# Last stage taken into the steps of the second edge pass, with a chunk's sums packed over three PSUM banks

## What was changed

Five things are changed. The last stage works on 60 chunks of 500 rows, on 125 partitions, and is cut into stages that stand in the step lists of the second edge pass; a node chunk starts some steps after the edge chunks that can still add to its columns (`node_steps`), so that with 60 chunks one starts in step 13, and one in every step from 35 to 80. The row means are taken off by a matmul with a centring matrix (`center`, identity less 1/128) and the first variance comes from squares on ScalarE, so the first round of statistics on VectorE is gone; the gamma product moves from GpSimd to VectorE, and the roots are made with Ln and Exp. The gate is made of Exp on ScalarE and an add and a reciprocal on VectorE in place of Sigmoid. The sums of one chunk lie packed over three PSUM banks, are released as a whole, and are added by VectorE in step k + 4, first in its step; before, one bank held a tile, and the add came last in step k + 3. The held sums of the first pass are packed over three banks in the same way. Buffers change in number: four to three for gathered rows in the first pass, three to two for maps and windows in the second.

```diff
...
+NODE_SLOTS = 3
+MID_SLOTS = 2
+LOAD_AHEAD = 3
+STORE_LAG = 3
 X1_LAG = 4
 PICKS = 5
 ROW_SLOTS = 6
-ROW_SLOTS0 = 4
+ROW_SLOTS0 = 3
 MAP_SLOTS0 = 2
-HELD_BANKS = 3
+HELD_BANK = 5
+SUM_BANK = 3
+ATT_BANK = 6
+MAP_SLOTS1 = 2
+DRAIN = 5
...
+def released(c, chunks):
+    return min(chunks, 1 + math.ceil(math.sqrt(chunks * (c + 1))))
+def node_steps(chunks):
+    at, steps = -1, {}
+    for c in range(chunks):
+        at = max(at + 1, released(c, chunks) + DRAIN - 1)
+        steps[at] = c
+    return steps
+def att_places(chunks, nodes):
+    place, before = {}, {}
+    last = {}
+    for s in sorted(nodes):
+        c = nodes[s]
+        place[c] = ATT_BANK + c % 2 if s < chunks + DRAIN else c % 8
+        before[c] = last.get(place[c], -1)
+        last[place[c]] = c
+    return place, before
+def interleaved(chunks, nodes, *stages):
+    for s in range(0, max(nodes) + STORE_LAG + 1):
+        for of, lag, fn in stages:
+            k = s - lag if of == "edge" else nodes.get(s - lag, -1)
+            if 0 <= k < chunks:
+                fn(k, k % ESLOTS, k // ESLOTS)
...
+def bank_pieces(tile, bank):
+    at, end = bank * 512 + tile % TPC * blocks(tile // TPC) * P, 0
+    n = blocks(tile // TPC) * P
+    cuts = [0] + [c for c in range(P, n, P) if (at + c) % 512 == 0] + [n]
+    return at, n, list(zip(cuts, cuts[1:]))
...
             def l1_loads(narrow):
                 if narrow:
-                    straight(EC, ESLOTS, (0, map_load(L1)))
+                    interleaved(EC, NODES_NARROW, ("edge", 0, map_load(L1)), ("node", -LOAD_AHEAD, x1_load), ("node", STORE_LAG, out_store))
...
+            def add_beta(c, u, i):
+                pool.wait_ge(x1_loaded[u], loads_done(i))
+                if c >= NODE_SLOTS:
+                    pool.wait_ge(n2["s"], c - NODE_SLOTS + 1)
+                pool.tensor_tensor(fxb[u], fx[u], be1_row[:, :].unsqueeze(1).to_broadcast([ROWS, TPC, D]), ALU.add).then_inc(n2["xb"], 1)
+            def gather1(k, u, i):
+                if k >= ROW_SLOTS:
+                    pool.wait_ge(summed, TPC * (k - ROW_SLOTS + 1))
+                    pool.nop(nofuse=True)
+                direct_gather(x1_dram, rows1, k, k % ROW_SLOTS, L1["gathered"][k % ROW_SLOTS])
             def l1_pool(narrow):
                 if narrow:
-                    direct_pass1()
-                    pool.wait_ge(added, ET)
+                    interleaved(EC, NODES_NARROW, ("edge", 0, gather1), ("node", 0, add_beta))
...
             def hold(k, u, i):
-                B = blocks(k)
                 pe.wait_ge(L0["y_rows"], k + 1)
+                if k:
+                    pe.wait_ge(held, TPC * k)
                 for t in range(TPC):
                     tile = k * TPC + t
-                    bank, at, free = held_place(tile)
+                    at, _, pieces = bank_pieces(tile, HELD_BANK)
                     pe.wait_ge(ends_marked, tile + 1)
-                    if at == 0 and free > 0:
-                        pe.wait_ge(held, free)
-                    pe.matmul(banks[bank][:, at:at + B * P], ends0[k % 2][0:ROWS, t, :], pick0[tile % PICKS][:, 0:B * P],
-                              start=True, stop=True).then_inc(held_summed, 1)
+                    for a, b in pieces:
+                        mm = pe.matmul(psum[:, at + a:at + b], ends0[k % 2][0:ROWS, t, :], pick0[tile % PICKS][:, a:b], start=True, stop=True)
+                    mm.then_inc(held_summed, 1)
...
             def sum_rows(k, u, i):
-                B = blocks(k)
+                if k:
+                    pe.wait_ge(added, TPC * k)
                 for t in range(TPC):
-                    pe.wait_ge(picked, k * TPC + t + 1)
-                    if later(k, 1):
-                        pe.wait_ge(added, (k - 1) * TPC + t + 1)
-                    pe.matmul(banks[4 + t][:, 0:B * P], rows1[k % ROW_SLOTS][0:ROWS, t, :], pick1[(k * TPC + t) % PICKS][:, 0:B * P],
-                              start=True, stop=True).then_inc(summed, 1)
+                    tile = k * TPC + t
+                    at, _, pieces = bank_pieces(tile, SUM_BANK)
+                    pe.wait_ge(picked, tile + 1)
+                    for a, b in pieces:
+                        mm = pe.matmul(psum[:, at + a:at + b], rows1[k % ROW_SLOTS][0:ROWS, t, :], pick1[tile % PICKS][:, a:b], start=True, stop=True)
+                    mm.then_inc(summed, 1)
...
+            def attend(place, before, c, u, i):
+                pe.wait_ge(x1_loaded[u], loads_done(i))
+                if before[c] >= 0:
+                    pe.wait_ge(n2["t"], before[c] + 1)
+                bank = banks[place[c]]
+                pe.matmul(bank[0:ROWS, 0:TPC * D], ident[0:ROWS, 0:ROWS], fx[u].rearrange("p j f -> p (j f)"), start=True, stop=False)
+                for j in range(TPC):
+                    mm = pe.matmul(bank[0:ROWS, j * D:(j + 1) * D], node_table[:, c * CHUNK + j * ROWS:c * CHUNK + (j + 1) * ROWS], center[:, :],
+                                   start=False, stop=(j == TPC - 1))
+                mm.then_inc(n2["att"], 1)
+            def attend_narrow(c, u, i):
+                pe.wait_ge(added, TPC * released(c, EC))
+                attend(*att_places(EC, NODES_NARROW), c, u, i)
...
             def l1_pe(narrow):
                 if narrow:
-                    straight(EC, ESLOTS, (2, hidden_rows), (1, turn_rows(L1, rows1)), (1, expand(L1)), (2, logit_rows), (3, sum_rows))
-                    pe.wait_ge(added, ET)
+                    interleaved(EC, NODES_NARROW, ("edge", 2, hidden_rows), ("edge", 1, turn_rows(L1, rows1)),
+                                ("edge", 1, expand(L1)), ("node", 0, attend_narrow), ("edge", 2, logit_rows), ("edge", 3, sum_rows))
...
-                    bank, at, free = held_place(tile)
-                    if at == 0:
-                        act.wait_ge(held_summed, tile + 4 // B)
+                    at, n, _ = bank_pieces(tile, HELD_BANK)
+                    if t == 0:
+                        act.wait_ge(held_summed, TPC * (k + 1))
                     if tile:
                         act.wait_ge(held, tile)
-                    act.copy(node_table[:, bass.ds(first, B * P)], banks[bank][:, at:at + B * P]).then_inc(held, 1)
+                    act.copy(node_table[:, bass.ds(first, n)], psum[:, at:at + n]).then_inc(held, 1)
...
-                act.activation(gate1[0:ROWS, u, :], banks[3][0:ROWS, 0:TPC], ACT.Sigmoid, bias=b2_col[0:ROWS, :]).then_inc(L1["weight"], 1)
+                act.activation(gate1[0:ROWS, u, :], banks[2][0:ROWS, CHUNK:CHUNK + TPC], ACT.Exp, bias=nb2_col[0:ROWS, :], scale=-1.0).then_inc(L1["weight"], 1)
+            def squares(nodes):
+                place, _ = att_places(EC, nodes)
+                return lambda c, u, i: square_rows(banks[place[c]], c, u, i)
+            def square_rows(bank, c, u, i):
+                act.wait_ge(n2["att"], c + 1)
+                if c >= NODE_SLOTS:
+                    act.wait_ge(n2["rsA"], c - NODE_SLOTS + 1)
+                if c >= MID_SLOTS:
+                    act.wait_ge(n2["out"], c - MID_SLOTS + 1)
+                for j in range(TPC):
+                    last = act.activation(ft[c % MID_SLOTS][:, j, :], bank[0:ROWS, j * D:(j + 1) * D], ACT.Square, accum_out=ssqA[:, u, j:j + 1])
+                last.then_inc(n2["squared"], 1)
+            def inverse_a(c, u, i):
+                act.wait_ge(n2["squared"], c + 1)
+                if c >= NODE_SLOTS:
+                    act.wait_ge(n2["t"], c - NODE_SLOTS + 1)
+                act.activation(rsA1[:, u, :], ssqA[:, u, :], ACT.Ln, bias=eps_sum[:, :]).then_inc(n2["logA"], 1)
+                act.wait_ge(n2["logA"], c + 1)
+                act.activation(rsA1[:, u, :], rsA1[:, u, :], ACT.Exp, scale=-0.5).then_inc(n2["rsA"], 1)
+            def inverse_b(c, u, i):
+                act.wait_ge(n2["mvB"], c + 1)
+                if c >= NODE_SLOTS:
+                    act.wait_ge(n2["out"], c - NODE_SLOTS + 1)
+                act.activation(rsB[:, u, :], mvB[:, u, :, 1:2].rearrange("p j o -> p (j o)"), ACT.Ln, bias=eps_row[:, :]).then_inc(n2["logB"], 1)
+                act.wait_ge(n2["logB"], c + 1)
+                act.activation(rsB[:, u, :], rsB[:, u, :], ACT.Exp, scale=-0.5).then_inc(n2["rsB"], 1)
+            def norm_out(c, u, i):
+                act.wait_ge(n2["mbB"], c + 1)
+                if c >= NODE_SLOTS:
+                    act.wait_ge(out_stored[u], 16 * i)
+                for j in range(TPC):
+                    last = act.activation(fo[u][:, j, :], ft[c % MID_SLOTS][:, j, :], ACT.Identity, bias=mbB[:, u, j:j + 1], scale=rsB[:, u, j:j + 1])
+                last.then_inc(n2["out"], 1)
             def l1_act(narrow):
                 if narrow:
-                    straight(EC, ESLOTS, (2, relu_rows), (1, copy_in(L1, xsT1, xdT1, L1["product"], True)), (2, sigmoid_rows))
```

(118 more changed lines are left out.)

118 lines of the change are left out of this document (45 added, 73 removed).

## What the kernel has to compute

```python
def _L0_gnn_ref(h, snorm_n, W_fc, gamma, beta, src, dst):
    z = h @ W_fc.T
    z_src = z[src]
    e = z_src * z[dst]
    m = segment_max(e, dst); ex = exp(e - m[dst])
    alpha = ex / segment_sum(ex, dst)[dst]
    hout = segment_sum(alpha * z_src, dst) * snorm_n
    hout = (hout - mean(hout, axis=0)) * rsqrt(var(hout, axis=0) + EPS) * gamma + beta
    return elu(hout)

def _L1_gnn_ref(x, edge_index, W1, b1, W2, b2, gamma, beta):
    src, tgt = edge_index
    h = relu(concatenate([x[src], x[tgt]], axis=1) @ W1 + b1)
    w = sigmoid(h @ W2 + b2)[:, 0]
    agg = segment_sum(w[:, None] * x[src], tgt)
    return layernorm(x + agg) * gamma + beta

x = layernorm(x + _L0_gnn_ref(x, ...))
x = layernorm(x + _L1_gnn_ref(x, ...))
```

## Where the time went without the edit

| what | value |
|---|---|
| times of three runs | 1560.16, 1560.77, 1566.74 us (median 1560.77) |
| the profiled execution: its time, its span | 1562.33 us, 1559.7 us |
| PE busy | 1036.3 us (66%) |
| DVE busy | 1274.6 us (82%) |
| ACT busy | 925.9 us (59%) |
| POOL busy | 921.7 us (59%) |
| mean DMA rate | 123 GB/s |

### Profiler output for the unedited kernel

The page is one execution under the profiler, slowest core; times in us unless marked ns, Lnnn a source line. Parts: engine busy times, 40 slices in busy tenths (PEclk is TensorE's granted clock), DMA queues, the critical chain, the costliest instruction groups (busy, mean ns, idle before and its releaser), DMA issues. The chain is left out here.

```text
span 1559.7 us, 24004 instructions
## 1 busy us (share of the span) xinstructions
PE 1036.3 (66%) x5378; PEld 767.1 (49%) x5378; DVE 1274.6 (82%) x3713; ACT 925.9 (59%) x2037; POOL 921.7 (59%) x693
## 2 busy tenths in 40 slices
PE   3667678888888820233332888899999986656661
PEld 2444456666656510122221566688887754434441
DVE  2999999999999869899997344566667659999998
ACT  8777777777777720488885333333322216777777
POOL 5887777677766000354443778788786416566653
PEclk9898998998999965555555899999999998788776
DMA  4443354444544147465655444555555502444443
GB/s 103 102 104 93 100 129 121 114 128 128 137 134 135 51 135 214 103 155 149 154 148 142 122 108 104 143 145 144 144 165 151 156 18 69 119 114 112 114 119 92
DMA packets 266387, 191.88 MB, mean 123 GB/s; under 512 B 44664, under 2 KB 252649, under 8 KB 266249
## 3 DMA queue, kind: packets, MB, share of 16 engines
q1 hardware_dynamic: 227849, 159.08, 38.1%
q0 software_dynamic: 38400, 31.28, 8.4%
HBM read 158.84 MB, written 30.90 MB: 122 GB/s over the span
## 5 line engine op out<-in xcount | busy, mean ns | idle before, releaser
L521 POOL DMA_INDIRECT arena<-in_x,idx_all x240 | 360.6, 1503 | 140.1 <-issue 76.4
L521 POOL DMA_INDIRECT arena<-x_scratch,idx_all x240 | 294.6, 1227 | 102.0 <-issue 83.1
L623 PE MATMUL psum<-arena 128*128 128x125 f32 x1776 | 220.7, 277 | 0.2 <-DMA arena<-in_x 0.2
L564 POOL TENSOR_TENSOR arena<-arena 128x600 f32<-128x600 f32 x50 | 72.4, 1449 | 236.5 <-ACT arena L900 236.5
L623 PEld LDWEIGHTS psum<-arena 128*128 128x128 f32 x1776 | 210.4, 194 | 0.8 <-issue 0.8
L681 PE MATMUL psum<-arena 125*128 125x256 f32 (+2 forms) x480 | 134.7, 427 | 112.5 <-ACT arena L811 97.6
L715 PE MATMUL psum<-ident,arena 128*120 128x128 f32 x250 | 66.1, 430 | 214.6 <-POOL arena L564 214.6
L1217 DVE TENSOR_SCALAR arena<-iota_f,rel_col,gate 125x256 f32<-125x256 f32 (+2 forms) x240 | 95.1, 462 | 133.6 <-ACT gate L937 128.7
L715 PEld LDWEIGHTS psum<-ident,arena 128*120 128x120 f32 x250 | 45.8, 213 | 235.1 <-POOL arena L564 213.2
L681 PEld LDWEIGHTS psum<-arena 125*128 125x128 f32 x480 | 85.5, 213 | 145.3 <-ACT arena L811 107.2
L932 ACT ACTIVATE arena<-psum,cols 128x500 f32<-128x500 f32 x60 | 40.6, 677 | 187.1 <-PE psum L737 187.1
(11 more groups left out here) (119 smaller groups left out, 2654.3 us busy)
## 6 DMA issues: line engine op xcount, KB each, us to landing
arena<-rel_scratch SPq DMA_DIRECT2D x120, 125.0 KB, 3.5
arena<-in_node_vec SPq DMA_DIRECT2D x50, 300.0 KB, 3.5
arena<-in_x SPq DMA_DIRECT2D x50, 300.0 KB, 4.0
x_scratch<-arena SPq DMA_DIRECT2D x50, 300.0 KB, 3.2
arena<-x_scratch SPq DMA_DIRECT2D x50, 300.0 KB, 3.9
out<-arena SPq DMA_DIRECT2D x50, 300.0 KB, 3.1
arena<-in_x SPq DMA_DIRECT2D x100, 128.0 KB
arena<-x_scratch SPq DMA_DIRECT2D x100, 128.0 KB
```

What stands on the lines that cost most here:

```text
L521: pool.indirect_dma_start(out=rows[u][0:ROWS, t, :], out_offset=None, in_=table, in_offset=bass.IndirectOffsetOnAxis(ap=idx_all[0:ROWS, k, ...
L623: mm = pe.matmul(banks[1][:, t * ROWS:(t + 1) * ROWS], L["windows"][v][:, (t * B + w) * D:(t * B + w + 1) * D], L["onehots"][v][:, at:at + ...
```

## Timing with the edit

Run time went down by 7.2%.

The changed kernel takes 1450.73 us (median of 4, 1446.86 to 1452.56) where the kernel before took 1562.02 us on the same chip (median of 4): a ratio of 0.928, 95% interval 0.925 to 0.931. The profiled execution has a span of 1450.1 us.

The account below looks back on a forecast made before the run. The prediction had TensorE and VectorE both filling late steps of the second edge pass, and ScalarE and VectorE alternating behind it. 285 us leave and 225 (115 in the pass, 110 behind) come back: 1500 us; given as 1503, range 1462 to 1548.

Parts of the forecast that it names:

- the gain would come from here: Second edge pass and last stage: node work moves into edge-pass steps; 39 of 60 node chunks start before step 60.
- 115 us to the pass: Second edge pass: steps 13 to 34 grow about 35 us, 35 to 46 about 38, 47 to 63 about 42.
- 2.5 us on TensorE: Cost of a 500-row node chunk on TensorE: eight short records and the long ones, about 2.5 us.
- 4.6 us on VectorE: Cost of a 500-row node chunk on VectorE: 5.5 us times 500/600, about 4.6 us.
- steps of about 9.5 us: Second edge pass, two-block windows with node work: about 9.5 us a step where it took 6.0 to 6.5.
- nearly level in a late step: Second edge pass, late steps: TensorE and VectorE both need 10.5 to 11 us where the step took 8.4.
- two-block steps of 6.0 us: Second edge pass of the old kernel: gathers set the step, 40 of them in 60 us, four a chunk.
- The rival: Edge and node chains meet on four engines: steps 13 us and more, tail 7, near 1590 us; chance of slower 0.09.
- 19 steps of 5.8 us: Behind the second edge pass: some 19 steps of node work alone at 5.8 us, 110 us.
- 0.46 us a row: ScalarE behind the pass: two rounds of four rows at 0.46 and 0.50 us and four small roots, 5.0 us.
- The first edge pass did not move: First edge pass, with its sums copied a chunk at a time: should hardly move.

## Review

### Why the prediction was right in direction and too careful in size

**The main cause.** The kernel is faster because 43 of the 60 chunks of the last stage now run in the steps of the second edge pass, next to edge work that left VectorE 35% and ScalarE 70% idle (busy 38.8 and 17.8 of 60 us from 1020 to 1080 us). With the changed kernel's node work put behind the pass again, and all else kept, it took 1575.0 us against 1450.7: 124 us are overlap, and without overlap the change would be a small loss (ratio 1.009). That the gain would come from here was forecast rightly. The price is TensorE's: it was full in most of the pass before (60.00 of 60 us from 1020 to 1080 us), and 43 chunks of 1.73 us of new matmuls are 74 of the 79 us by which the pass grew.

**The pass grows by less than was forecast.** The prediction added 115 us to the pass (35 in steps 13 to 34, 38 in steps 35 to 46, 42 behind them), taking 2.5 us on TensorE and 4.6 us on VectorE for a node chunk, and steps of about 9.5 us where the windows of the sums have two blocks of 128 columns (two-block steps) and 10.5 to 11 us where they have three. Measured: the last sum is added at 1353.3 us where it was at 1274.0, 79 us more (25, 25 and 29 in the same parts); a step takes 8.26 us with two blocks and 9.95 with three. This is the step of the prediction that failed, and the failed terms are the two costs:

- TensorE pays 1.73 us, not 2.5. It sets the three-block steps: 8.25 us before and 1.73 make the 10.0 that were measured. The cost was taken from the old last stage, where the short matmul records took 333 ns at a granted clock near 0.8. The clock is part of it: in the changed kernel the centring matmul takes 272 ns in the pass, at a granted clock of 1.00, and 342 ns behind it, at 0.72.
- VectorE pays 3.1 us and 0.15 for the shift, not 4.6. The forecast 9.5 us of a two-block step rests on this cost, as 6.5 and 2.5 us on TensorE make only 9.0. The cost was the old stage's 5.5 us scaled by 500/600 rows, which kept work that the diff removes. The first statistics and moments went (1.2 us for 500 rows), but the new product costs almost as much (four rows, 1.1 us). The rest of the fall is in other places. The old stage made the small shift twice a chunk at 602 ns, as the row below shows, and the new one makes it once at 147. It also took reciprocals and normalised one row in five on VectorE. The addition of x1 fell too (0.69 us for 512 elements where the old one took 1.12 for 640).

```profile
L1172 DVE SCALAR_TENSOR_TENSOR arena<-arena 120x5 f32<-120x5 f32 x100 | 56.7, 602 | 0.1
```

**What sets a late step.** The prediction said that TensorE and VectorE come out nearly level in a late step, both at 10.5 to 11 us. In the late steps, with three-block windows, they do not: TensorE is busy 90.0 of 90 us and VectorE 75.7. Leaving out three quarters of the centring matmuls took such a step from 9.95 to 9.25 us, leaving out three quarters of VectorE's products and statistics left it at 9.99, and both gave 9.25 again. Close to level they are in the two-block steps: 8.26 us in the changed kernel, 8.09 with TensorE's work left out, 8.02 with VectorE's, 7.78 with both. There some 0.3 us a step beyond TensorE's own work are left open when both are left out. The prediction also let the gathers set two-block steps of 6.0 us in the old pass; the relus came every 6.5 us there, with TensorE busy 60.00 of 60 us. The rival, that the chains of four engines make the steps 13 us and more and the kernel 1590 us, did not come about. A load that VectorE waited for (32.4 us in 25 waits) was issued a step earlier; 8.4 us in two waits were left, the waits for the gate grew by 11.4 us, and the time was 1448.9 us, not measurably less. The late steps stayed at 10.0 us, as TensorE is full in them.

**The remainder.** 19 steps of 5.8 us, 110 us, were forecast behind the pass; it is 96.8 us for 17 chunks, and one step is 4.73 us from one product to the next. ScalarE was charged 0.46 us a row for the squares, the old price of a normalisation, 1.84 us for four rows; each takes 0.28 us and starts before the one ahead is done, and four took 1.14 us. Four rows of output took 1.66 us where 2.0 were charged. The order of things was right: in the remainder ScalarE is busy 70 of 96 us and VectorE 60, and both wait for each other.

**What had no term of its own.** The adds put first and four steps on do nothing to the time: with the adds put back last and three steps on it was 1451.4 us. With the node work behind the pass, the packed sums and all else kept, the last add came at 1274.3 us against 1274.0 before. The first edge pass did not move, as forecast: VectorE was busy 533.1 us of the first 600 before and 533.7 after.

The sum came to 1500 us: of the 49 us by which it was too high, 36 are steps of the pass (115 forecast, 79 measured) and 13 the remainder (110 and 96.8), and both erred to the same side.

The Trainium skill, in the page "Perfetto Trace Analysis", section "Optimization Strategy" (under "Identifying Performance Opportunities"), says that where the most-contended engine changes over time, "performance may be improved by interleaving those regimes". This case agrees, with 124 us. It also shows the other half: interleaved regimes cost what they share, here 79 us of a longer pass for 189 us taken off behind it.

### What to carry to other kernels

When a stage bound by one engine is moved into a stage bound by another, add up each engine's work in a joint step from the new instructions, one by one, and at the clock of the host stage; a total scaled from the old stage keeps work that the change takes out. If the host stage keeps one engine full, its share of the moved work is the first price to get right: here 43 chunks of 1.73 us on TensorE are 74 of 79 us. Read such a share from the start of its first instruction to the start of the one behind it; the groups' busy times overlap and gave 2.1 us. Ask for each kind of step apart which engine sets it: a cut of TensorE's work showed in the three-block steps and hardly in the two-block ones, where only both cuts together showed. And the part that can't be overlapped (here 17 chunks that wait for the last columns) has a chain of its own, worth pricing as steps between two engines that wait for each other.

### What the runs showed that was not expected

The transfers of the node chunks delay the load of the edge map. In the pass that load (125 KB) took 4.1 us from issue to landing before (median of 12, 1140 to 1240 us) and 7.3 us after, when an x1 load and an output store of 250 KB each stand ahead of it in the same issuing order. With the node work put behind the pass, and these two transfers with it, the load took 4.0 us again in the same stretch. The Trainium skill, in "DMA: Bandwidth & Descriptors", section "Two DMAs through the same engine are not ordered", says that within one queue of one DMA engine descriptors start in order. The longer landing agrees with that, but the DMA engines were also busier (share 0.65 where it was 0.55), and no run tells the two apart. Issued a step earlier the load still took 7.2 us, but hardly anybody waited for it.

The reworked stage run alone is slower than the old one by 10 us although VectorE does 81 us less in it (188 against 269 us): ScalarE, with the squares on it, has 222 us of work where it had 193, and the two wait for each other in turns, 4.73 us for a chunk of 500 rows. Whether the old form of the stage would have overlapped as well was not run; that the rework pays by the VectorE time it frees in the pass is not shown.
